# Layers 1 to 3 of an eight-core decoder: keys of attentions 2 and 3 made one layer sooner, new instruction order, next weights two experts at a time

## What was changed

The preparation of the keys for attention 2 moves from the experts of layer 1 to those of layer 0 (after the gated biases of the first tile), that for attention 3 from the experts of layer 2 to those of layer 1; attention 1's stays where it was, and layer 2 prepares none. SyncE in layer 0 now stores and places the keys of attention 1, waits for the placing, stores and places those of attention 2, and only then issues layer 1's weights. In every layer, expert e's weights are issued only when those of expert e - 2 have landed. The table of durations given to the scheduler is new (placing 12.62 us where it was 4.06 us, among others), so are the priority offsets, and with them the order on every engine and, for some copies and norms, the engine. The lower query parts (`cut2`) become a step of their own, and so does adding the output bias (`biased`, GpSimd). GpSimd clears KOPS in pieces of two rows of 512 bfloat16 each, which are 512 floats a partition, with as many bytes in all. The diff, cut to its core:

```diff
...
-DMA_US = {"k_store": 3.66, "k_place": 4.06, "ctx_there": 2.38, "x_there": 0.03}
+DMA_US = {"k_store": 2.82, "k_place": 12.62, "ctx_there": 3.68, "x_there": 0.05}
-LATENCY = 0.354
-PATIENCE = {"pe": 0, "act": 0.27, "dve": 0, "pool": 0.38, "sp": 0.8}
+LATENCY = 0.358
+PATIENCE = {"pe": 0, "act": 0.11, "dve": 0, "pool": 2.26, "sp": 2.27}
...
@@ -222,7 +226,7 @@
     def add(self, step, *after, us=None, engine=None):
-        engine = AT.get(step[:2]) or engine or next(e for e, names in ENGINES.items() if step[1] in names)
+        engine = AT.get(step) or AT.get(step[:2]) or engine or next(e for e, names in ENGINES.items() if step[1] in names)
         self.tasks[step] = (engine, ENGINES[engine][step[1]] if us is None else us,
                             list(dict.fromkeys(x for x in after if x in self.tasks)))
@@ -587,17 +591,19 @@
             copies = "dve" if a else "act"
             add((a, "turn", t), first, *([(*before, HEADS - 1)] if before else []))
-            for name, after in (("kept", "turn"), ("project", "kept"), ("high", "project"), ("cut", "high")):
+            if a:
+                add((a, "biased", t), first)
+            for name, after in (("kept", "turn"), ("project", "kept"), ("high", "project"), ("cut", "high"), ("cut2", "cut")):
                 add((a, name, t), (a, after, t), engine=copies if name in ("kept", "high") else None)
             for g in range(2):
-                add((a, "place", t, g), (a, "cut", t), (a, "placed", t, g - 1))
+                add((a, "place", t, g), (a, "cut2", t), (a, "placed", t, g - 1))
                 add((a, "placed", t, g), (a, "place", t, g), engine=copies)
         def score_steps(steps, a, t, heads):
             for i in heads:
                 c = HEADS * t + i
-                steps.add((a, "scores", t, i), (a, "placed", t, 1), (prior(a), "k_place"), (prior(a), "k_copied", i // 2), (prior(a), "k_copied_v", i // 2),
+                steps.add((a, "scores", t, i), (a, "placed", t, 1), (f"k{a}", "k_place"), (prior(a), "k_copied", i // 2), (prior(a), "k_copied_v", i // 2),
                           (a, "scores", (c - 1) // HEADS, (c - 1) % HEADS), (a, "maxima", (c - 2) // HEADS, (c - 2) % HEADS))
                 steps.add((a, "maxima", t, i), (a, "scores", t, i), (a, "maxima", (c - 1) // HEADS, (c - 1) % HEADS),
                           (prior(a), "staircase"))
@@ -936,10 +949,9 @@
                 part = [QPARTS[:, i, t * P:(t + 1) * P] for i in range(3)]
                 dve.wait_ge(*s["q_hi"].at(t + 1))
                 dve.scalar_tensor_tensor(rest, q, col(f"bq{a}"), part[0], ALU.add, ALU.subtract).then_inc(*s["q_rest"].plus(1))
-                dve.wait_ge(*s["q_rest"].at(t + 1))
-                dve.tensor_copy(part[1], rest).then_inc(*s["q_mid"].plus(1))
-                dve.wait_ge(*s["q_mid"].at(t + 1))
-                dve.tensor_tensor(part[2], rest, part[1], ALU.subtract).then_inc(*s["q_lo"].plus(1))
+            def project_low(t):
+                queries_low(dve, s, t)
             def scores(t, i):
                 c = HEADS * t + i
@@ -1118,7 +1135,9 @@
                     norm_root(pool, first, t, t + 1)
                 pool.wait_ge(*s["f_rstd"].at(NT))
                 for m in range(2):
-                    pool.memset(KOPS[HALF * (1 - m):HALF * (2 - m), 0, m::2, :].bitcast(F32), 0.0).then_inc(*s["k_zero"].plus(1))
+                    for p in range(0, NP, 2):
+                        ins = pool.memset(KOPS[HALF * (1 - m):HALF * (2 - m), 0, m + 2 * p:m + 2 * p + 3:2, :].bitcast(F32), 0.0)
+                    ins.then_inc(*s["k_zero"].plus(1))
                     pool.wait_ge(*s["k_zero"].at(m + 1))
                 pool.memset(V[:, :, :, :], 1.0).then_inc(*s["v1"].plus(1))
                 pool.memset(E[:, :], float(np.e))
@@ -1127,7 +1146,9 @@
                     ins = pool.memset(IOTA[:, :, e], float(e))
                 ins.then_inc(*s["iota"].plus(1))
                 pool.wait_ge(*s["iota"].at(1))
-                pool.memset(KOPS[:, 1, :, :].bitcast(F32), 0.0).then_inc(*s["k_zero"].plus(1))
+                for p in range(0, 2 * NP, 2):
+                    ins = pool.memset(KOPS[:, 1, p:p + 2, :].bitcast(F32), 0.0)
+                ins.then_inc(*s["k_zero"].plus(1))
                 pool.wait_ge(*s["k_zero"].at(3))
                 pool.wait_ge(*s["specials"].at(1))
                 pool.wait_ge(*s["warmed"].at(1))
@@ -1278,7 +1299,10 @@
             names = NORM_NAMES + "turned kept routed lg_read sub ex gates up h_made down y_used "
             names += "g_turned g_kept b2_made b2_added " if one_up else "acted "
             names += {0: "scaled x_made no_mask zero unseen ", 1: "biased ", 2: "", 3: "biased done stored "}[l]
-            f = signals.phase("ffn", names + (PREP_NAMES + LOADED if prep else ""), F)
+            f = signals.phase("ffn", names + (LOADED if prep else ""), F)
+            made = {0: (1, 2), 1: (3,)}.get(l, ())
+            for a in made:
+                keys_of[a] = signals.phase("ffn", PREP_NAMES, f"k{a}")
             s0, weights, *_ = before
             norms = 2 if l == 0 else 1
             if prep:
...
@@ -1338,60 +1362,68 @@
...
-            def key_steps():
-                add = steps.add
-                add((F, "keys"), (l, "added", 1))
-                if prep == 2:
-                    add((F, "masked"), (F, "keys"))
-                else:
-                    add((F, "k_kept"), (F, "keys"))
-                kept = (F, "masked" if prep == 2 else "k_kept")
-                add((F, "values"), kept)
-                add((F, "v_kept"), (F, "values"))
-                add((F, "k_high"), kept)
-                add((F, "k_rest"), (F, "k_high"))
-                add((F, "k_mid"), (F, "k_rest"))
-                add((F, "k_low"), (F, "k_mid"))
-                add((F, "k_place"), (F, "k_low"))
+            def key_steps(a):
+                K, add = f"k{a}", steps.add
+                add((K, "keys"), (l, "added", 1), (f"k{a - 1}", "v_kept") if a == 2 else None, (f"k{a - 1}", "k_store") if a == 2 else None)
+                if a == 2:
+                    steps.tasks[K, "keys"][2].append((F, "second", 0))
+                kept = (K, "masked" if a == 2 else "k_kept")
+                add(kept, (K, "keys"))
+                add((K, "values"), kept)
+                add((K, "v_kept"), (K, "values"))
+                add((K, "k_high"), kept)
+                add((K, "k_rest"), (K, "k_high"))
+                add((K, "k_mid"), (K, "k_rest"))
+                add((K, "k_low"), (K, "k_mid"))
+                add((K, "k_store"), (K, "k_low"))
+                add((K, "k_place"), (K, "k_store"))
             if prep:
-                key_steps()
+                for a in made[:1]:
+                    key_steps(a)
                 if l == 0:
                     steps.add((F, "staircase"))
             expert_steps(0)
             if prep:
+                for a in made[1:]:
+                    key_steps(a)
                 expert_steps(1)
                 query_steps(steps, prep, 0)
                 steps.tasks[prep, "turn", 0][2].append((F, "gates", 1, 0))
                 score_steps(steps, prep, 0, range(HEADS))
                 if l == 0:
                     steps.add((F, "unseen"), (F, "exponentials", 1))
-                sum_steps(steps, prep, 0, 2 * ups, 2 * NE, None, [(F, "v_kept"), (F, "second", 1)])
+                sum_steps(steps, prep, 0, 2 * ups, 2 * NE, None, [(f"k{a}", "v_kept") for a in made] + [(F, "second", 1)])
                 query_steps(steps, prep, 1, (prep, "maxima", 0))
                 score_steps(steps, prep, 1, range(HEADS))
                 sum_steps(steps, prep, 1, 2 * ups, 2 * NE)
             def sync(sp):
                 if prep:
-                    for part in range(3):
-                        keys_store(sp, f, SK, part)
-                    keys_place(sp, f, prep, SK)
+                    for a in made:
+                        if a > 1:
+                            sp.wait_ge(*keys_of[a - 1]["k_placed"].at(K_PLACED))
+                        for part in range(3):
+                            keys_store(sp, keys_of[a], SK, part)
+                        if a == 2:
+                            for m in range(2):
+                                one = slice(HALF * m + ONE, HALF * m + ONE + 1)
+                                sp.dma_start(KOPS[one, 0, m::2, :], SPECIALS[one, :].unsqueeze(1).to_broadcast([1, NP, SK]))\
+                                  .then_inc(*f["no_mask"].plus(16))
+                            sp.wait_ge(*f["no_mask"].at(32))
+                        keys_place(sp, keys_of[a], a, SK)
                     for e in range(NE):
                         sp.wait_ge(*f["down"].at(nch * (NE * (tiles - 1) + e + 1)))
+                        if e >= 2:
+                            sp.wait_ge(*f[f"w{e - 2}"].at(16))
                         sp.dma_start(W[:, e, 0:EW[prep]], d[f"we{prep}"][e]).then_inc(*f[f"w{e}"].plus(16))
```

(107 more changed lines are left out.)

79 lines of the change are left out of this document (39 added, 40 removed).

## The computation

```python
x = x + xattn0(layernorm(x), ctx, ctx, mask0)        # 16 heads of 8, 256 queries, 512 keys
x = x + experts0(layernorm(x))                       # top 2 of 8, width 512, gelu
x = x + xattn1(layernorm(x), ctx, ctx, stairs mask)
x = x + experts1(layernorm(x))                       # width 352, gelu(a) * b
x = x + xattn2(layernorm(x), ctx, ctx, key mask, query mask)
x = x + experts2(layernorm(x))                       # width 256, silu(a) * b
x = x + xattn3(layernorm(x), ctx, ctx)
x = x + layer3(layernorm(x))                         # convolution, self-attention, experts of width 512

def attention(q, k, v):                              # per head
    scores = q @ k.T / sqrt(8)
    return softmax(mask(scores)) @ v
```

## Where the time went without the edit

| what | before |
|---|---|
| median of 3 runs | 344.83 us (344.48 to 346.56) |
| the profiled execution | 348.26 us; span 346.5 us on its slowest core |
| busy, TensorE / VectorE / ScalarE / GpSimd | 87% / 65% / 50% / 21% of the span |
| keys placed into KOPS, per attention | 6 DMAs, 768 KB |
| GpSimd's three clears of KOPS | 1.80 us twice (64x2048 floats), 3.51 us (128x4096 floats), from 7.3 to 16.2 us |

### One profiled run, no edit

The page is one execution under the profiler, slowest core; times in us unless marked ns, Lnnn a source line. Parts: engine busy times, 40 slices in busy tenths (PEclk is TensorE's granted clock), DMA queues, the critical chain, the costliest instruction groups (busy, mean ns, idle before and its releaser), DMA issues.

```text
span 346.5 us, 8686 instructions; the slowest of 8 cores (340.5 to 346.5 us)
## 1 busy us (share of the span) xinstructions
PE 302.1 (87%) x3340; PEld 226.2 (65%) x3340; DVE 223.6 (65%) x692; ACT 173.2 (50%) x350; POOL 73.8 (21%) x159
## 2 busy tenths in 40 slices
PE   6797999999889988999889898999499885887994
PEld 3233576889777757999866556999056463644594
DVE  5868898657569795666496585687484952363323
ACT  2132577877437458332346457434057471454373
POOL 9902011239002022141011002370100110010300
PEclk9659899999989999999999999999789998675799
DMA  7991000011854000013740000014920000000000
GB/s 183 314 297 42 0 4 3 2 45 53 216 189 158 2 3 4 0 53 95 213 144 4 0 2 3 2 65 111 338 113 2 2 3 2 0 0 2 1 2 8
DMA packets 11238, 23.18 MB, mean 67 GB/s; under 512 B 1773, under 2 KB 6718, under 8 KB 11070
## 3 DMA queue, kind: packets, MB, share of 16 engines
q1 hardware_dynamic: 10910, 22.50, 21.5%
q10 hardware_dynamic: 288, 0.13, 0.1%
HBM read 21.32 MB, written 1.25 MB: 65 GB/s over the span
## 4 chain that ended last, share of the span: by engine, by line
PE 51%; DVE 14%; issue 9%; DMA 8%; SPq 8%; ACT 6%; POOL 3%; POOLq 0%; ACTq 0%; DVEq 0%
DMA KOPS<-k_parts 8%; PE PS L819 8%; SPq L495 8%; PE PS L1660 7%; DVE NM L956 7%; PE PS L745 6%; PE PS L794 6%; PE PS L1674 3%; ACT PT L906 3%; PE PS L1230 3%; PE PS L724 2%; PE PS L789 2%; PE PS L425 2%; DVE SEEN L953 1%; PE PS L1228 1%
## 5 line engine op out<-in xcount | busy, mean ns | idle before, releaser
L906 ACT ACTIVATE PT<-PS 128x1024 f32<-128x1024 f32 (+1 forms) x64 | 61.8, 982 | 20.8 <-PE PS L794 17.8
L745 PE MATMUL PS<-KOPS,QOP 128*128 128x512 bf16 x128 | 47.7, 409 | 16.0 <-DMA KOPS<-k_parts 8.2
L1674 PE MATMUL PS<-W,H 128*128 128x128 f32 (+1 forms) x352 | 59.9, 281 | 0.2 <-DVE H L1562 0.2
L956 DVE TENSOR_REDUCE NM<-PS 128x1 f32<-128x512 f32 x80 | 51.3, 685 | 8.2 <-PE PS L745 7.1
L1660 PE MATMUL PS<-XNT,W 128*128 128x128 f32 (+1 forms) x384 | 53.4, 276 | 0.0
L1674 PEld LDWEIGHTS PS<-W,H 128*128 128x128 f32 (+1 forms) x352 | 49.9, 194 | 2.3 <-DVE H L1562 0.8
L1660 PEld LDWEIGHTS PS<-XNT,W 128*128 128x128 f32 (+1 forms) x384 | 47.7, 187 | 1.2 <-issue 0.6
L1593 ACT ACTIVATE H<-PS,C 128x128 f32<-128x128 f32 x96 | 33.6, 366 | 19.5 <-PE PS L1660 15.2
L794 PE MATMUL PS<-QOP,KOPS 128*128 128x128 bf16 (+3 forms) x512 | 39.0, 222 | 0.9 <-ACT PT L906 0.9
L794 PEld LDWEIGHTS PS<-QOP,KOPS 128*128 128x128 bf16 x512 | 32.2, 100 | 9.4 <-issue 1.9
L552 POOL CAST HL<-NM 128x4 bf16<-128x4 f32 x36 | 6.9, 192 | 145.7 <-DVE NM L956 72.3
(11 more groups left out here) (220 smaller groups left out, 434.9 us busy)
## 6 DMA issues: line engine op xcount, KB each, us to landing
W<-in_we SPq DMA_DIRECT2D x16, 512.0 KB, 11.0
W<-in_we SPq DMA_DIRECT2D x8, 544.0 KB, 6.8
W<-in_we SPq DMA_DIRECT2D x8, 384.0 KB, 7.2
k_parts<-KPARTS SPq DMA_DIRECT2D x9, 128.0 KB, 1.7
KOPS<-k_parts SPq DMA_DIRECT2D x6, 192.0 KB
WA<-in_wattn SPq DMA_DIRECT2D x1, 1024.0 KB
KOPS<-k_parts SPq DMA_DIRECT2D x6, 128.0 KB
R<-in_rows SPq DMA_DIRECT2D x1, 648.0 KB
```

Source lines behind the costliest of these rows:

```text
L745: pe.matmul(bank(2 + i % 2), QOP[:, i // 2, t * P:(t + 1) * P], KOPS[:, a % 2, i, :], start=True, stop=True).then_inc(*s["scored"].plus(1))
L906: act.activation(filled(PT[:, u % 8, :]), filled(PS[u % 2 * 2][:, :]), ACT.Exp, scale=SCALE)\
L956: dve.tensor_reduce(m, x, AX.X, ALU.max).then_inc(*s["maxed"].plus(1))
L1674: pe.matmul(bank(4 + r % 2)[:, 0:P], H[0:z, u % 4, j, :], W[0:z, e, down0 + c * P:down0 + (c + 1) * P], start=(c == 0), stop=(c == nch - 1 ...
```

## Timing with the edit

New time over old: 0.9677, so faster.

The changed kernel takes 335.1 us (median of four runs, 332.46 to 335.96) against 345.4 us (median of 13 runs of the kernel before); the ratio on record is 0.9677, 95% interval 0.9606 to 0.9749 (the two medians give 0.970). Two more runs of the changed kernel, at 348.0 and 366.4 us, in which cores of one die ran at a lower clock than the other's, are left out, as such runs are throughout. The profiled execution took 332.46 us, with a span of 330.4 us on its slowest core, where the kernel before had 346.5 us.

A forecast was written before the change was run, and what follows sets the result against it. TensorE, busy 87% of the span, was taken as the bound, leaving only its idle time or overlap to win. 4.3 + 2 + 2 + 1, near 9 us, less about 2 us, gave 7 us: 338 us, between 332 and 346 us.

The forecast's parts named there:

- Cutting the clears removes no bytes; nothing comes from it.: GpSimd's clears of KOPS: cutting them into pieces leaves the bytes the same, so no gain was counted.
- The chain of waits: Expert layers: waits end in placing the next attention's keys, 9.3 to 9.7 us each; TensorE idles 8.2 us in all.
- 4.3 us and about 2 us: Attention 3: keys placed a layer sooner win back the 4.3 us wait and about 2 of 7.1 us idled later.
- Attention 2: 2 us, attention 1: 1 us: Attention 2's wait goes, 2 us; attention 1's is only shortened by an order expecting a longer placing, 1 us.
- The even split of 3.9 us of waits: Waits before attentions 1 and 2, 3.9 us together, estimated as 2 us each.
- Moved and not removed: The keys' products, splits and copies were expected to change place, with none of that work saved.
- The 2 us set aside for a denser layer 0: Layer 0: about 2 us deducted for its denser work and for steps reordered for no profile reason.
- The other side: Layer 1's experts wait 10 us at about 138 us for weights: 348 us; chance of slower by over 1%, 0.12.

The follow-up runs named there:

- the idle time filled: Kernel before, clears whole, plus two unread products into an unused bank while TensorE waits for the second tile's norm; ratio 1.0007 (0.9966 to 1.0048).

## Review

### Why the prediction held in its number and missed its main cause

The forecast was 338 us, within 332 to 346 us, faster; measured 335.1 us. That the number came out so well is in good part luck: 7 us were expected, all from the keys and the order around them, and the keys gave 2.9 us. In the traces 8.3 of 14.5 us are won before attention 0 has ended, in a place that the forecast had written off.

**The main cause.** The first attention starts 8.5 us sooner (first exponential at 27.5 us in place of 36.0 us), mainly because two limits that lay side by side were both taken away. One: GpSimd's clears of the key operand, 1.8 and 3.5 us each, held up VectorE's norm (1.54 us in place of 0.35) and a cast (2.78 us); TensorE idled 2.17 us on the norm, and its granted clock was 0.50 to 0.61 from 12 to 20 us. In the changed kernel, with the clears in pieces, the same norm took 0.42 us and the clock stayed at 1.00. Two: GpSimd's program had the staircase mask, which only attention 1 needs, behind the wait for ten late loads; one line near the end of the change lets it pass ahead of that wait. Before, the wait held it until 28.6 to 31.4 us, and behind the mask the split maxima that the first exponential needs. With pieces alone in the kernel before, the end of attention 0 moved from 62.0 to 61.2 us, and with both to 55.2 us. The wait moved alone in the kernel before was not run; TensorE waited only 0.16 us for those maxima there, so little is to be expected of it. In the changed kernel, putting the wait back cost 8.6 us of time (335.1 to 343.7), putting the clears back whole cost 3.4 us (338.5). The two prices aren't to be added. In time the two edits together gave the kernel before 3.2 us (345.4 to 342.2), and taking the sooner keys out of the changed kernel cost 2.9 us; some 4 of the 10.3 us no run splits. Neither is the last 1.5 us at the start explained: it can come from the new order, from the copies that moved from VectorE to ScalarE, or from the cores whose clock still fell with both edits in the kernel before.

How firm the link from the clears to the clock is, the cores show. With whole clears it was below 1.00 from 12 to 20 us on all 8 cores of the kernel before, on all 8 of it with the idle time filled, and on 6 of 8 of the changed kernel with its clears whole again. With pieces it was on 7 of 40 cores, in five profiled executions: none of the changed kernel and of it with the keys later, 2 of 8 of it with the wait put back, 2 of 8 of the kernel before with pieces alone and 3 of 8 with both edits. Of these seven, two had a norm held up for 1.57 us in spite of the pieces; the other five had not, and why their clock fell stays open.

**"Cutting the clears removes no bytes; nothing comes from it."** This is the step that failed. The clears were weighed by their bytes, and their own time indeed grew a little (3.66 to 3.99 us for the first two together, 3.51 to 3.75 us for the third). They had to be costed by what VectorE did under them. The trace of before had it: one norm at 1.54 us among sixteen with a median of 0.35 us, and TensorE's wait of 2.2 us for it. The Trainium skill, on the page "SBUF — State Buffer", section "Who interferes with whom", says that copies, casts and tensor_scalar operations of VectorE in a two-port mode and GpSimd contend for a shared port pair, and that the second to start is blocked for the whole instruction of the first. The traces agree where the clears are whole: the cast took 2.78 us under a 3.51 us clear and ended when it did. In pieces they go further on two cores: with GpSimd's wait put back in the changed kernel, a norm begun during eight short clears ended only with the last of them, 1.57 us after its start.

**The line on GpSimd's wait** wasn't weighed at all. In the trace of before it showed as an idle time of 11.9 us on an engine that is busy for 21% of the span, and TensorE waited only 0.16 us for it, since its own low clock had made the maxima just as late. It became the limit when the first one went.

**The chain of waits misled.** The forecast took TensorE's idle time (8.2 us for the placings, 7.1 us in attention 3), or work to be overlapped, as all that could be won. But a busy TensorE at half its clock is not at its limit: before, it counted as busy for 7.6 of the 8 us from 12 to 20 us on the slowest core, with half of the work that the slowest core did after (products of about 7,800 columns in all against 15,900). The Trainium skill, on the page "TensorE: Matmul & The Clock Gate", Part 1, tells of two levels, 1.2 and 2.4 GHz, and of activity that releases the lower one; the clocks of 0.50 and 1.00 here are those two.

**Attention 3: "4.3 us and about 2 us".** Measured: 6.0 us less in that stretch, of which the sooner keys are 5.1 us (69.1 us with the keys made late again, 64.0 us with them sooner). The mechanism and nearly the size held: the first scores ran at 232.1 us, right after their queries, and nothing waited for a placing.

**Attention 2: 2 us, attention 1: 1 us.** Mis-sized. The even split of 3.9 us of waits into 2 and 2 was wrong from the start: the trace of before has 2.7 us ahead of attention 1 and 1.2 us ahead of attention 2. Attention 2's stretch gained 0.9 us, attention 1's lost 2.1 us. With the keys late again attention 1's stretch is 2.6 us shorter, so making the keys of attention 2 there costs more than the 1 us won by an order that expects a longer placing (with the keys late again the wait ahead of attention 1 is 0.9 us in place of 2.7). "Moved and not removed" was right for the whole and wrong by stretch: the work left attention 3's and entered attention 1's. Over the three stretches sooner keys are worth 3.3 us in the traces, and 2.9 us in the times (338.0 to 335.1). The 2 us set aside for a denser layer 0 were about right.

**The other side (348 us, experts of layer 1 waiting for weights behind two placings)** did not happen: no wait for weights stands among TensorE's waits of the changed kernel.

What follows attention 3 is 1.4 us shorter in the trace (61.6 to 60.2 us); over the other profiled kernels it lies between 59.4 and 61.6 us, so nothing is built on it. Loading the weights two experts at a time wasn't tried by itself.

### What to carry to other kernels

Where a granted clock is low behind a short idle time, ask what held up the instruction before it: an instruction that takes a multiple of its usual time under another engine's long one is a lead, even when both engines look idle enough. When one limit of a start-up is removed, look at once for what stands just behind it, above all a wait for late loads early in an engine's program: an idle time that costs nothing today becomes the price of the next change. And judge a change of many parts stretch by stretch on all cores, since the total can be right for the wrong reason.

### What was not expected of the hardware

- A clear by GpSimd of 128x4096 floats in one instruction (3.51 us) stretched a VectorE cast of 0.23 us to between 2.7 and 3.5 us; in 8 pieces of 512 floats it took 3.83 us in all in the kernel before, and casts begun under the pieces took 0.41 to 0.42 us on its eight cores.
- Pieces help most of the time only: in one execution of a kernel with pieces the norm took 0.34 to 0.64 us on six cores and 1.57 us, to the end of the last piece, on two.
- In one execution of one program, two cores that idled for 1.18 and 1.25 us kept TensorE's full clock, and one that idled for 1.82 us ran at 0.50 of it from 12 to 20 us: 5.4 us at the first exponential hung on it (32.9 against 27.5 us), and the slowest core sets the time. The length of the one idle time doesn't decide it: in the changed kernel 1.35 us left the clock full, and in the kernel before with both edits it fell to 0.50 on a core whose idle times were 0.31, 0.25 and 0.65 us.
- The wait for ten late loads ended at 28.6 to 31.4 us on the cores of the kernel before, though the clear that stood behind it reads none of them; the same wait put back in the changed kernel cost 8.6 us.
